# Layer 3 of a four-layer graph network: scatter indices and shifted kinds prepared for two groups per instruction

**Profiler page.** One profiled execution on the slowest core, in us unless ns is written; L12 is line 12 of the kernel. 1 busy time (PEld: TensorE's weight loads), 2 busy tenths in 40 slices (PEclk: granted clock), 3 DMA queues, 4 the chain that ended last, 5 costly groups with the idle time before them and its releaser, 6 DMA issues. The chain is left out here.

```text
span 15029.7 us, 342826 instructions
## 1 busy us (share of the span) xinstructions
PE 9816.7 (65%) x102876; PEld 7494.9 (50%) x102877; DVE 10076.5 (67%) x25598; ACT 6461.3 (43%) x12931; POOL 9137.3 (61%) x9803
## 2 busy tenths in 40 slices
PE   3988889999933444444444445568857566667777
PEld 3766666666621222222222245556646455566667
DVE  4222224444435888888888867767756799999996
ACT  0555554444411111111111168736668644456664
POOL 2777777777746777777777766625510044456664
PEclk9999999999965555555555566679965555599998
DMA  3444444444424333333333356524466588733332
GB/s 99 161 151 153 153 151 147 151 153 152 151 61 114 134 137 136 133 133 138 137 133 133 114 170 179 166 85 159 159 162 191 161 269 266 262 93 96 95 96 64
DMA packets 929546, 2177.77 MB, mean 145 GB/s; under 512 B 277078, under 2 KB 294454, under 8 KB 911823
## 3 DMA queue, kind: packets, MB, share of 16 engines
q1 hardware_dynamic: 494774, 1079.91, 24.1%
q0 software_dynamic: 313120, 595.86, 12.7%
q10 hardware_dynamic: 121592, 501.29, 8.7%
HBM read 1075.42 MB, written 1100.91 MB: 145 GB/s over the span
## 5 line engine op out<-in xcount | busy, mean ns | idle before, releaser
L654 POOL DMA_INDIRECT g0ring<-rows_dram,g0idx x3125 | 2985.5, 955 | 1232.4 <-issue 934.4
L1351 POOL DMA_INDIRECT records_dram<-e1rec,e1slot x3125 | 3044.0, 974 | 995.4 <-issue 932.0
L908 DVE SCALAR_TENSOR_TENSOR g0state<-g0state,g0flag,g0ring 128x48 f32<-128x48 f32 x3125 | 839.3, 269 | 1952.1 <-DMA g0ring<-rows_dram,g0idx 1870.8
L1306 PE MATMUL e1gp<-e1w,e1hidden 97*128 97x96 f32 x3126 | 785.8, 433 | 1807.1 <-DVEq L1411 1592.3
L1306 PEld LDWEIGHTS e1gp<-e1w,e1hidden 97*128 97x128 f32 x3126 | 695.5, 327 | 2437.1 <-issue 1956.8
L2176 PE MATMUL t3ps<-t3ring,t3hot 128*128 128x144 bf16 x17792 | 1209.9, 227 | 535.8 <-DVE t3hot L2190 535.8
L2190 DVE TENSOR_SCALAR t3hot<-r_iota,t3small 128x512 bf16<-128x512 bf16 x3892 | 1535.5, 462 | 19.7
L2129 POOL DMA_INDIRECT granules_dram<-g3rows,g3idx x556 | 539.4, 970 | 1627.3 <-DVE g3idx L2098 1601.8
L2244 POOL TENSOR_TENSOR acc<-acc,t3part 128x192 f32 x1668 | 1103.2, 661 | 638.9 <-ACT t3part L2220 432.9
L2176 PEld LDWEIGHTS t3ps<-t3ring,t3hot 128*128 128x128 bf16 x17792 | 1107.3, 98 | 638.3 <-DVE t3hot L2190 638.3
L1332 ACT ACTIVATE e1attrT<-e1tp 80x512 f32<-80x512 f32 x391 | 231.4, 592 | 2546.1 <-PE e1tp L1298 2546.1
(11 more groups left out here) (396 smaller groups left out, 26471.9 us busy)
## 6 DMA issues: line engine op xcount, KB each, us to landing
records_dram<-g0zero ACTq DMA_DIRECT2D x128, 1390.0 KB
s1ring<-records_dram SPq DMA_DIRECT2D x139, 1280.0 KB
granules_dram<-e1zero ACTq DMA_DIRECT2D x128, 1251.0 KB
t2ring<-granules_dram SPq DMA_DIRECT2D x556, 288.0 KB, 3.0
t3ring<-granules_dram SPq DMA_DIRECT2D x556, 288.0 KB, 2.8
g3codes<-dst_codes_dram SPq DMA_DIRECT2D x556, 256.0 KB
spread_dram<-g0zero ACTq DMA_DIRECT2D x130, 1012.5 KB
e1spread<-spread_dram SPq DMA_DIRECT2D x130, 972.0 KB
```

What stands on the lines that cost most here:

```text
L654: gp.indirect_dma_start(ring[:, s, b, :], None, d.rows0, bass.IndirectOffsetOnAxis(ap=idx[:, s, b:b + 1], axis=0)).then_inc(gathered[s], 16)
L908: v.scalar_tensor_tensor(state[:, s, b, :], prev, flag[:, s, b:b + 1], ring[:, s, b, 0:H], ALU.min, ALU.max).then_inc(dv, 1)
L1306: last = pe.matmul(gp_ps[q][:, m * 2 * H:(m + 1) * 2 * H], lhsT=hidden[:, q, m * P:(m + 1) * P], rhs=w2[:, :], start=True, stop=True)
L1351: gp.indirect_dma_start(d.records, bass.IndirectOffsetOnAxis(ap=slot[:, s, b:b + 1], axis=0), rec[:, s, b, :], None).then_inc(scattered[s] ...
```

**Timings so far.**

- time before, median of 3: 15035.98 us (15028.67 to 15038.75)
- profiled execution, own time: 15031.34 us
- its span in the trace: 15029.7 us
- busy over the span: PE 65%, DVE 67%, ACT 43%, POOL 61%
- index copies (L2098): 556, from 11988.9 to 13143.3 us: 2.08 us each group
- shifts of kinds (L2187): 556, from 13171.5 to 14881.0 us: 3.08 us each group
- DMA in 12100 to 13100 us: 267 GB/s, busy share 7 to 8 tenths or more in each slice
- ScalarE's idle before L2115, ended by the landing of a scatter: 177.2 us, 254 of 556 times

**Reference program.**

```python
h = jnp.maximum(_layernorm(x, axis=-1), 0.0)
x = x + _L3_gnn_ref(h, edge_weight, L3_gnn_W, L3_gnn_b, edge_index, edge_type_4)
...
    hs = h[src]
    outs = []
    for r in range(N_REL):                       # N_REL = 4
        w = jnp.where(edge_relation == r, norm_vals, jnp.float32(0.0))
        msg = hs * w[:, None]
        outs.append(jax.ops.segment_sum(msg, dst, num_segments=n_nodes))
    hcat = jnp.concatenate(outs, axis=1)
    return hcat @ W + b
```

**Change tried.** In the gather, the even group of each pair copies the indices of both groups (128x2) in one instruction, after waiting for the scatters that used both slots last; the odd group copies nothing and waits for no scatter on VectorE. GpSimd's count of ready indices goes by pairs. In the sum, the even group shifts the kinds of both groups (128x16); `small` is twice as wide, and each group's one-hots read their half. The tile `part` is renamed `kept`.

```diff
--- before.py
+++ after.py
@@ -2094,8 +2094,10 @@
                         onehot(i + (q + 2) // 4, (q + 2) % 4)
                     if not (first and q == 0):
                         drop_mid(g - 1, (q - 1) % 4)
-                    wait_again(v, moved[q], i, 16)
-                    v.tensor_scalar(idx[:, q:q + 1], r.sidx[:, bass.ds(g, 1)], 0.0, None, ALU.add).then_inc(idx_ready, 1)
+                    if q % 2 == 0:
+                        wait_again(v, moved[q], i, 16)
+                        wait_again(v, moved[q + 1], i, 16)
+                        v.tensor_scalar(idx[:, q:q + 2], r.sidx[:, bass.ds(g, 2)], 0.0, None, ALU.add).then_inc(idx_ready, 1)
                     drop_high(g, q)
             turn(0, first=True)
             with v.Fori(1, NG // 4 - 1) as i:
@@ -2124,7 +2126,7 @@
             with gp.Fori(0, NG // 4) as i:
                 for q in range(4):
                     gp.wait_ge(split, i * 4 + (q + 5))
-                    gp.wait_ge(idx_ready, i * 4 + (q + 1))
+                    gp.wait_ge(idx_ready, i * 2 + (q // 2 + 1))
                     gp.sem_inc(go, 1)
                     gp.indirect_dma_start(d.granules, bass.IndirectOffsetOnAxis(ap=idx[:, q:q + 1], axis=0),
                                           rows[:, q, :, :, :].rearrange("p b k f -> p (b k f)"), None).then_inc(moved[q], 16)
@@ -2142,7 +2144,7 @@
     with ExitStack() as ctx:
         sb = lambda n, s, t=F32: ctx.enter_context(nc.sbuf_tensor("t3" + n, s, t))
         ring, hot = sb("ring", [P, 4, G, GW], BF16), sb("hot", [P, 2, G, NR * P], BF16)
-        small, part = sb("small", [P, 2, G]), sb("part", [P, 2, 2, 2 * GW])
+        small, kept = sb("small", [P, 2, 2 * G]), sb("kept", [P, 2, 2, 2 * GW])
         banks = ctx.enter_context(nc.psum_tensor("t3ps", [P, 4, 2, 512], F32))
         landed = [sem(f"t3_landed{q}") for q in range(4)]
         summed, hot_ready, taken, added, step_done, go, small_ready, gap_ready, hot_a, dv = (
@@ -2182,49 +2184,52 @@
             step = Steps(v, dv)
             step(v.memset(acc[:, :, :], 0.0))
 
-            def onehot(g, u):
-                v.wait_ge(summed, g + 3)
-                v.tensor_scalar(small[:, u, :], r.kind[:, bass.ds(g * G, G)], -256.0, None, ALU.add).then_inc(small_ready, 1)
-                v.wait_ge(small_ready, g + 1)
+            def onehot(i, q):
+                u, part = q % 2, q // 2
+                v.wait_ge(summed, i * Q + (q + 3))
+                if u == 0:
+                    v.tensor_scalar(small[:, part, :], r.kind[:, bass.ds((i * Q + q) * G, 2 * G)], -256.0, None, ALU.add).then_inc(small_ready, 1)
+                    v.wait_ge(small_ready, i * 2 + (part + 1))
                 for b in range(NV):
-                    last = v.tensor_scalar(hot[:, u, b, :], r.iota4[:, :], small[:, u, b:b + 1], None, ALU.is_equal)
+                    last = v.tensor_scalar(hot[:, u, b, :], r.iota4[:, :], small[:, part, u * G + b:u * G + b + 1], None, ALU.is_equal)
                 last.then_inc(hot_ready, 1)
 
             onehot(0, 0)
-            onehot(1, 1)
+            onehot(0, 1)
             with v.Fori(0, NG // Q - 1) as i:
                 for q in range(Q):
-                    onehot(i * Q + (q + 2), q % 2)
-            for q in range(2):
-                onehot(NG - 2 + q, q % 2)
+                    onehot(i + (q + 2) // Q, (q + 2) % Q)
+            for q in (2, 3):
+                onehot(NG // Q - 1, q)
 
         @block.scalar
         def _(act):
             act.sem_inc(added, 2)
 
-            def onehot(g, u):
+            def onehot(i, q):
+                g, u, part = i * Q + q, q % 2, q // 2
                 act.wait_ge(summed, g + 3)
-                act.wait_ge(small_ready, g + 1)
+                act.wait_ge(small_ready, i * 2 + (part + 1))
                 for b in range(NV, G):
-                    last = act.activation(hot[:, u, b, :], r.iota4[:, :], ACT.Abs, bias=small[:, u, b:b + 1], scale=-1.0)
+                    last = act.activation(hot[:, u, b, :], r.iota4[:, :], ACT.Abs, bias=small[:, part, u * G + b:u * G + b + 1], scale=-1.0)
                 last.then_inc(gap_ready, 1)
                 act.wait_ge(gap_ready, g + 1)
                 flat = hot[:, u, NV:, :].rearrange("p b f -> p (b f)")
                 act.activation(flat, flat, ACT.Relu, bias=1.0, scale=-1.0).then_inc(hot_a, 1)
             onehot(0, 0)
-            onehot(1, 1)
+            onehot(0, 1)
...
-                act.activation(part[:, q % 2, :, :], banks[:, q, :, 0:2 * GW], ACT.Copy).then_inc(taken, 1)
+                act.activation(kept[:, q % 2, :, :], banks[:, q, :, 0:2 * GW], ACT.Copy).then_inc(taken, 1)
...
-                    onehot(i * Q + (q + 2), q % 2)
+                    onehot(i + (q + 2) // Q, (q + 2) % Q)
...
-                    onehot(NG - 2 + q, q)
+                    onehot(NG // Q - 1, q + 2)
...
```

More of the change, by code:

```diff
@@ L2243, in _ @@
                         gp.sem_inc(go, 1)
-                        gp.tensor_tensor(to, to, part[:, q % 2, :, :].rearrange("p a (r k f) -> p (a r) k f", r=2, k=3)[:, :, k, :],
+                        gp.tensor_tensor(to, to, kept[:, q % 2, :, :].rearrange("p a (r k f) -> p (a r) k f", r=2, k=3)[:, :, k, :],
                                          ALU.add).then_inc(added if k == 2 else step_done, 1)
```

**Outcome.** Slower: a run takes 1.5% more time than it did.

| | before | after |
|---|---|---|
| median | 15034.55 us (15028.67 to 15038.75, 6 runs) | 15268.97 us (15257.15 to 15273.25, 6 runs) |
| ratio, 95% interval | | 1.0154, 1.0143 to 1.0164 |
| profiled execution, its span | 15031.34, 15029.7 us | 15257.15, 15255.5 us |
| gather: index copies, a pair of groups | 4.16 us | 5.20 us |
| sum: shifts of kinds, a group | 3.08 us | 2.96 us |

The kernel became slower by 234 us (226 between the two profiled executions). By stages of the two traces: the gather went from 4.16 to 5.20 us a pair, 278 x 1.04 = +289 us, and the sum gained 556 x 0.117 = 65 us, together +224.

What follows compares the result with a forecast made beforehand. VectorE was taken to set the pace of both stages. Gather +80 us and sum -60 us gave +20, put at +30 because landings vary: 15066 us, between 14965 and 15150.

Steps and rivals of the forecast that it cites:

- The mechanism: Gather: the pair's copy waits for the scatter of three groups before, ahead of drop_high; two pairs last at least 8.9 us.
- the size of the landing: Gather: from the end of drop_mid to the scatter's landing, taken as 5.2 us, adding 80 us over 278 pairs.
- bad case: Gather: a landing of 5.7 us after drop_mid, as read for one scatter, would add 150 us.
- fewer scatters in flight: Gather: with fewer scatters in flight the landing was taken as 5.2 us instead of the 5.7 us read.
- The pair's work: Gather: VectorE from an index copy to the end of the second drop_mid, 3.8 us, or 3.7 without the second copy.
- small slip of arithmetic: Gather: a landing of 4.7 us was said to add almost 15 us.
- small saving: Gather: dropping the second index copy cuts VectorE's work per pair from 3.8 to 3.7 us.
- The sum: Sum stage: 278 shifts saved at 0.20 us give 56 us, 60 us in all, up to 110.
- The excess of the long shifts: Sum: shifts of up to 577 ns instead of 160 wait behind GpSimd adds, which would hit the next one-hot; little counted.
- The rival of the prediction: Landings quicken to 4.6 us, gather even or 10 us faster, sum gains 80: 14950 us; chance of any speedup 0.25.

**Why the prediction was wrong, though its direction was right.**

**Main cause.** The double copy of indices has to wait for the scatter of three groups before, where the single one waited for four, and it stands ahead of all of VectorE's other gather work. That scatter lands on average 6.52 us after its group's drop_mid, so VectorE stands still for 2.8 us at every second pair, 393 us in all against 34 before. With the indices in eight columns, so that no copy waits for a recent scatter, the same change took 14987.21 us in place of 15268.97; with nothing but the earlier wait added to the kernel before, it took 15220.7 us, 184 us more than its reference. The other part of the gather's loss, about 105 us, is that the scatter lands later still once the odd groups' copies are gone.

**The mechanism was forecast, and its equation holds.** The prediction said that two pairs last at least VectorE's work of one pair (from a copy to the end of the second drop_mid behind it) plus the time from a drop_mid to the landing. That work took 3.89 us behind the copies that had waited, so half of (3.89 + 6.52) is 5.20 us a pair; measured 5.20. For the earlier wait alone, half of (3.84 + 5.85) is 4.84; measured 4.82.

**The step that failed is the size of the landing.** The prediction took 5.2 us from the end of drop_mid to the landing, with 5.7 as the bad case, arguing that fewer scatters in flight would land sooner. It was 6.52. Half of the 1.3 us difference, times 278, is 183 us of the gather's 289 where 80 were forecast; the term alone put the time outside the range of 14965 to 15150. The pair's work, 3.89 us where 3.7 were taken, adds another 26 us.

The 1.3 us have three parts. About 0.4 us were missing under the old pace already: over all scatters of the kernel before, the last completion signal came on average 5.42 us after the end of drop_mid (4.48 us after GpSimd's start), and a waiting copy starts some 0.2 us behind such a signal. The prediction rightly took less than the 5.7 us of a scatter that had been waited for, but went below the average, as it held that fewer scatters in flight would land sooner. In the full change they didn't: the DMA engines' mean rate fell from 267 to 212 GB/s, yet the last signal came on average 4.98 us after the start over all scatters, where it had been 4.48, and the awaited one was later than the average. Another 0.2 to 0.3 us came with the earlier wait alone (5.85 us), where VectorE already works in bursts of four groups and stands still in between. The last 0.7 us came only with the odd groups' missing copy. A small slip of arithmetic is beside the point: by the prediction's own equation a landing of 4.7 us adds 11 us, not almost 15.

The loads of codes are needed for the late landing: with an eighth of their bytes, and all else as in the full change, the awaited scatter landed 3.20 us after its start in place of 5.62, and the kernel, which then leaves out part of the work, took 14929.18 us in its one run. The Trainium skill, DMA: Bandwidth & Descriptors, section Latency and other measured facts, gives HBM's access latency as 0.2 us on average and 2 us at high load, with a smaller fixed cost of a DMA at lighter load. The direction agrees with this pair of runs, 2.4 us sooner at a lighter load; no run here tells latency from queueing in the DMA engines, nor was the kernel before run with light loads.

**A second cause was not forecast at all.** Of the gather's 289 us, the earlier wait explains 184. The other 105 come from the copy that the odd groups no longer make, and which the prediction had booked as a small saving. With an unread 128x1 copy put back in its place the kernel took 15152.72 us, and the awaited landing came back from 5.62 to 4.80 us after the start; two single copies in place of the double one, without the odd group's, took 15278.37 us. The width of the copy and GpSimd's counting by pairs are thereby excluded.

By which route 0.06 us of VectorE's stream in every second group delays a landing by 0.8 us was not isolated by a run, but the traces point to the first scatter of each burst, one before the awaited one. Without the odd groups' copy it started 0.04 to 0.07 us after a one-hot of VectorE had begun (12502.19 against 12502.13), and its first DMA packet moved 2.7 us after its start; with the idle copy it started up to 0.02 us ahead of the one-hot (12602.19 against 12602.20), and its first packet moved after 1.54 us. This held in every burst but the first of the two slow kernels (276) and of the two with a copy in each group (282). The order alone is not enough: with the light loads of codes the one-hot was ahead too, and the first packet moved after 1.77 us. How the first scatter's late packets hold back the second is not shown. The second scatter's own place isn't it, as it is 0.07 to 0.08 us ahead of a one-hot with and without the idle copy.

**The sum was right.** Forecast as 60 us gained, 56 of them from 278 undisturbed shifts at 0.20 us; the traces show 65, and the sum's half alone gained 67 (14969.37 us, ratio 0.9957, interval 0.9940 to 0.9973). The excess of the long shifts, 0.56 us against 0.16, was rightly not counted as gain. Each long one ended 0.03 us after a GpSimd add, and the one-hots took over most of that waiting: their mean went from 462 to 473 ns, some 41 us over 3892 of them. The Trainium skill, SBUF — State Buffer, section Who interferes with whom, has a VectorE instruction in a two-port mode and a GpSimd instruction contend for a shared port pair, which the one that issues first keeps for its whole instruction. The trace agrees: the 138 shifts that began 0.15 us into an add all ended 0.03 to 0.04 us after it; which mode they ran in no row shows.

**The rival of the prediction**, landings that quicken to 4.6 us at a slacker pace and a sum gaining 80 us for 14950 us, failed at its first condition: landings did not quicken, the awaited one took 6.52 us from drop_mid. The sum gained 65 us, not 80. The kernel had to be freed of the wait, or of the load on the DMA engines, to come near that time.

**What to carry to other kernels.**

Before merging two small instructions of a ring into one, count what the merged one waits for: it takes the latest of the waits and stands at the earliest of the places, and what it costs is decided by all that stands behind it in the engine's stream, not by its own 168 ns. Deepening the ring of the small operand alone (eight columns of 4 bytes here) takes the wait out again and turned +234 us into -49 us. A landing time read under one order of issues doesn't hold under another: the awaited scatter landed 4.88 us after its start with the earlier wait alone and 5.62 us with one 0.14 us copy fewer in every second group. Start from the average of all landings, not below it, and price such a wait with a margin upward.

**What the runs showed of the hardware that was not expected.**

- An unread instruction of 0.14 us in every second group made the kernel 0.8% faster (15152.72 against 15278.37 us without it, measured side by side), by a scatter landing 0.8 us sooner. The landing moved by more than ten times the 0.06 us by which VectorE's stream was shifted.
- Under full loads of codes, a scatter that GpSimd started 0.04 to 0.07 us after a VectorE one-hot of 0.5 us moved its first packet 2.7 us after its start, and one started up to 0.02 us before the one-hot after 1.54 us. Under light loads the late order took 1.77 us.
- Under otherwise like instructions the awaited scatter landed between 3.2 us (light loads of codes) and 5.6 us (full loads, in bursts) after GpSimd began it, while GpSimd's own instruction took 0.97 us in each case.
- In the full change the first scatter of a burst, seen by ScalarE's waits, landed 4.63 us after its start and the second, 1.8 us behind it, at 5.62 us.
